# Differential attention in quads of four query tiles: stationary values, score matmuls of height 64, routing masks on GpSimd

## The chip, the cores and the metric

One core of one Trainium2 chip runs the whole kernel. Its engines are TensorE (PE, with its weight loads as PEld), VectorE (DVE), ScalarE (ACT), GpSimd (POOL) and SyncE (SP, which issues most DMAs). The metric is the device time of one execution in microseconds. Before the change it is 3913.83 us, the median of 3 runs (3909.44 to 3914.09).

## The reference

`x` has 8 batches of 1024 tokens with 512 features, in float32. One transformer layer is computed:

```
q, k, v = x @ wq.T, x @ wk.T, x @ wv.T     # 4 heads, each 2 x 64 for q and k, 128 for v
q, k    = rope(q), rope(k)
probs   = softmax(q k^T / 128**-0.5)       # divided by SCALING, for both subs of a head
diff    = probs[sub 0] - lam * probs[sub 1]
attn    = rms_norm(diff @ v) * subln_weight
x       = layernorm(x + attn @ wout.T)
scores  = softmax(x @ gate_w.T); top 6 of 64 experts, 128 places in each
x       = layernorm(x + routed experts + shared expert)
```

All products stay close to float32: an operand is split into a high and a low float32r part, and a product is taken as high·high + high·low + low·high.

## The kernel before, in words

Four stages run one after another: `project` (q, k, v and rope), `attend`, `experts`, `finish`. Only `attend` is touched.

`attend` walks over 256 steps: 8 batches of 32, in a batch 4 heads (outer) and 8 tiles of 128 queries (inner). A step works on 128 queries of one head against all 1024 keys. Each engine has its own program for a step (`pe_turns`, `act_turns`, `dve_turns`), written out by hand for the 32 steps of a batch: batch 0 by itself, batches 1 to 7 as a loop, and then a tail. The engines meet by semaphores alone, so the order of the work is the order in which these functions issue it. A result is taken up one or more steps later, by fixed lags:

- Scores (PE, L496 and L497): q's two parts lie above each other on 128 rows, and are multiplied with k_hi and then k_lo: 8 matmuls 512 wide into `ps_s0` and `ps_s1`, one per sub. Sub 0 waits for its exponential of the step before (`exp_done[0]`), sub 1 for its own, four matmuls later.
- Row maxima of the two subs (DVE, L709), their exponentials (ACT, L627), a weight from the row sums (DVE L658), and one step later the difference of the two (DVE, L666).
- Two steps later: 8 transposes of the difference into `ps_t` (PE, L507), a copy to `diff_hi` (ACT, L583), and the low part: its first half on DVE (L672), its second half by a matmul with the negative identity into the same `ps_t` (PE, L535) and a copy (ACT, L602).
- Three steps later the values: 16 matmuls 256 wide (L525, L526). Parts of the difference are stationary and [v_hi | v_lo] moves, into `ps_o`. ACT copies one half out (L599), DVE adds the other (L642) into `raw`, ACT sums its squares (L609).

The loads of the next head are issued by SP: 12 DMAs for q and k every 8 steps, and one for v.

Beside these steps the output of the previous batch is worked off, one tile of 128 tokens per four steps, in four pieces: piece 0 normalises and transposes the heads (POOL L780 to L790, PE L549, ACT L593, DVE L677), piece 1 multiplies with `wout` (12 matmuls 512 wide) and adds x (DVE L684 to L689, then POOL L798 to L803), piece 2 normalises and transposes the result (ACT L575, PE L560, ACT L587, DVE L692), and piece 3 takes the gate's 12 matmuls 64 wide. The routing of a tile runs one tile later: `dve_route` (L711) finds the top 6, their hits over 64 experts (`hit`, 128 x 6 x 64), the mask (a reduction of `hit`, L742, and L745), the place in an expert's list (PE L541 and L542, POOL `hit_pos` L814, DVE L754) and the slot (L757 to L767). POOL then scatters (token, gate) pairs by 6 indirect DMAs (L820) and waits for them before the next tile (L824). After the last batch, a tail of 32 turns works off the 8 tiles of batch 7.

## Time and profile before

| | |
|---|---|
| median of 3 runs | 3913.83 us |
| profiled execution, span | 4009.9 us |
| first to last attention row maximum, with its tail | about 600 to 2564 us |
| busy, whole span: PE | 3462.3 us (86%) |
| DVE | 2606.1 us (65%) |
| ACT | 1993.6 us (50%) |
| POOL | 1442.9 us (36%) |

The profiled execution's own time is its span; it stands 2.5% above the median of the runs without a profile. Busy shares are averages over four stages with different limits, so what the change is worth is read from the attention stage alone. In the listings, a row's first number is the start in us, the second the duration in us; matmuls are pipelined, so what one costs is the distance to the start of the next. A bracket at the end of a row gives the idle time before it and what ended it.

### The profile page before, as it was taken

Reading aid. Unit: us, or ns where it says so; the run is one execution under the profiler, and the core shown is the slowest. Engines: PE = TensorE matmul, PEld = TensorE weight load, DVE = VectorE, ACT = ScalarE, POOL = GpSimd, SP = SyncE. Lnnn points to the kernel's source line nnn. Section 1 sums busy time; section 2 is a strip of 40 time slices with the busy share of each in tenths; the row PEclk is TensorE's granted clock in tenths of the full one; section 3 lists DMA queues with packets and bytes.
Section 4 is the critical chain, followed back from the end, with each engine's and each line's share of the span. In section 5 each row is a group of like instructions: output and inputs, shape, how many; then the busy total and the mean of one; then the engine's idle time right before and its main releaser. Section 6 shows DMA issues by size and latency. Waiting matters only on the chain. (4 is left out here: it accounts for less than half of the span.)

```text
span 4009.9 us, 61177 instructions
## 1 busy us (share of the span) xinstructions
PE 3462.3 (86%) x18948; PEld 2965.3 (74%) x18948; DVE 2606.1 (65%) x4553; ACT 1993.6 (50%) x3642; POOL 1442.9 (36%) x1496
## 2 busy tenths in 40 slices
PE   8999969998989989898888985299999999999990
PEld 7888859777777777777777774178887788878870
DVE  6777759888878878888887884244444444444434
ACT  2222228766666666666666661144444344444434
POOL 0000000344343433343443435344454545554442
PEclk9999989999999999999999996599999999999995
DMA  6666675434443433443442421255555555555548
GB/s 241 226 229 225 220 219 115 105 91 104 103 102 88 116 89 87 115 98 78 114 101 78 116 67 48 96 161 153 150 166 166 151 152 156 162 168 144 151 126 342
DMA packets 287215, 563.59 MB, mean 141 GB/s; under 512 B 35744, under 2 KB 102880, under 8 KB 282352
## 3 DMA queue, kind: packets, MB, share of 16 engines
q1 hardware_dynamic: 248624, 493.24, 40.7%
q0 software_dynamic: 36032, 50.60, 7.1%
q10 hardware_dynamic: 2304, 16.78, 1.0%
q8 instruction: 108, 1.77, 0.2%
q14 instruction: 147, 1.20, 0.1%
HBM read 375.19 MB, written 185.54 MB: 140 GB/s over the span
## 5 line engine op out<-in xcount | busy, mean ns | idle before, releaser
L709 DVE TENSOR_REDUCE att_neg_max<-att_ps_s 128x1 f32<-128x1024 f32 x512 | 623.1, 1217 | 181.2 <-PE att_ps_s L497 138.8
L627 ACT ACTIVATE att_prob<-att_ps_s,att_neg_max 128x1024 f32<-128x1024 f32 x512 | 573.6, 1120 | 326.0 <-DVE att_neg_max L709 274.9
L525 PE MATMUL att_ps_o<-att_v,att_diff_hi 128*128 128x256 f32 x2048 | 523.2, 293 | 17.8 <-issue 9.2
L526 PE MATMUL att_ps_o<-att_v,att_diff_lo 128*128 128x256 f32 x2048 | 502.3, 283 | 0.0
L496 PE MATMUL att_ps_s<-att_k_hi,att_q 128*128 128x512 f32 x1024 | 432.6, 423 | 78.0 <-issue 46.0
L1040 POOL TENSOR_TENSOR exp_w_lo<-exp_w_raw,exp_w_hi 128x2816 fp32r<-128x2816 f32 x63 | 401.5, 6373 | 272.9 <-ACT exp_w_hi L1031 272.9
L820 POOL DMA_INDIRECT slots<-att_entry,att_slot x390 | 398.7, 1022 | 248.0 <-DVE att_token L767 131.7
L497 PE MATMUL att_ps_s<-att_k_lo,att_q 128*128 128x512 f32 x1024 | 427.1, 417 | 0.0
L525 PEld LDWEIGHTS att_ps_o<-att_v,att_diff_hi 128*128 128x128 f32 x2048 | 391.9, 191 | 23.9 <-issue 23.4
L526 PEld LDWEIGHTS att_ps_o<-att_v,att_diff_lo 128*128 128x128 f32 x2048 | 393.0, 192 | 0.0
L666 DVE SCALAR_TENSOR_TENSOR att_diff<-att_prob,att_weight 128x1024 f32<-128x1024 f32 x256 | 328.0, 1281 | 5.1
L583 ACT CAST att_diff_hi<-att_ps_t 128x1024 fp32r<-128x1024 f32 x256 | 257.5, 1006 | 101.1 <-remote 94.7
L496 PEld LDWEIGHTS att_ps_s<-att_k_hi,att_q 128*128 128x128 f32 x1024 | 205.0, 200 | 136.4 <-issue 77.8
L507 PEld LDWEIGHTS att_ps_t<-att_ident,att_diff 128*128 128x128 f32 x2048 | 253.7, 148 | 59.2 <-issue 19.7
L507 PE MATMUL att_ps_t<-att_ident,att_diff 128*128 128x128 f32 x2048 | 282.3, 284 | 13.1 <-DVE att_diff L666 6.2
L76 PE MATMUL exp_ps_ab<-exp_x_t_hi,exp_sw_hi 128*128 128x512 f32 x704 | 282.4, 401 | 0.0
L798 POOL TENSOR_TENSOR att_var_eps<-att_mean_var,att_eps_col 128x1 f32<-128x1 f32 x64 | 12.0, 187 | 743.8 <-DVE att_mean_var L689 743.8
L78 PE MATMUL exp_ps_ab<-exp_x_t_hi,exp_sw_lo 128*128 128x512 f32 x704 | 275.5, 391 | 0.0
L77 PE MATMUL exp_ps_ab<-exp_x_t_lo,exp_sw_hi 128*128 128x512 f32 x704 | 275.0, 391 | 0.0
L497 PEld LDWEIGHTS att_ps_s<-att_k_lo,att_q 128*128 128x128 f32 x1024 | 206.7, 202 | 43.6
L1200 DVE TENSOR_TENSOR exp_hid<-exp_ps_ab,exp_silu 128x512 f32<-128x512 f32 x80 | 55.1, 688 | 255.0 <-ACT exp_silu L1169 255.0
L76 PE MATMUL proj_ps_qk<-proj_x_hi,proj_wqk_hi 128*128 128x512 f32 x512 | 200.0, 391 | 14.6 <-DVE proj_wqk_lo L211 14.6
(216 smaller groups left out, 8735.3 us busy)
## 6 DMA issues: line engine op xcount, KB each, us to landing
exp_w_raw<-in_w_t SPq DMA_DIRECT2D x64, 1408.0 KB
att_q<-q_parts SPq DMA_DIRECT2D x132, 256.0 KB
att_k_hi<-k_parts SPq DMA_DIRECT2D x132, 256.0 KB
att_k_lo<-k_parts SPq DMA_DIRECT2D x132, 256.0 KB
att_v<-v_parts SPq DMA_DIRECT2D x33, 1024.0 KB
v_parts<-proj_v_out SPq DMA_DIRECT2D x64, 512.0 KB, 3.4
exp_w_raw<-in_w_t SPq DMA_DIRECT2D x64, 512.0 KB, 3.9
proj_x_raw<-in_x_t SPq DMA_DIRECT2D x17, 1024.0 KB, 7.1
```

The source lines that it names most:

```text
L76: nc.tensor.matmul(out, lhs[0], rhs[0], start=first, stop=False)
L78: return nc.tensor.matmul(out, lhs[1], rhs[0], start=False, stop=last)
L496: nc.tensor.matmul(ps_s[s][:, cols], q_buf[h % 2][:, s, q_cols], k_hi[h % 2][:, s, cols], start=True, stop=False)
L497: last = nc.tensor.matmul(ps_s[s][:, cols], q_buf[h % 2][:, s, q_cols], k_lo[h % 2][:, s, cols], start=False, stop=True)
L507: last = nc.tensor.matmul(ps_t[:, t, :], diff[jl % 2][:, t * P : t * P + P], ident[:], is_transpose=True, start=t <= TILES // 2, stop=t < ...
L525: nc.tensor.matmul(ps_o[:, 0 : 2 * VD], diff_hi[i][:, t, :], v_buf[h % 2][:, t, :], start=t == 0, stop=False)
L526: last = nc.tensor.matmul(ps_o[:, 0 : 2 * VD], diff_lo[i][:, t, :], v_buf[h % 2][:, t, :], start=False, stop=t == TILES - 1)
L627: nc.scalar.activation(prob[s][i][:], ps_s[s][:], ACT.Exp, bias=neg_max[:, s, i : i + 1], accum_out=total).then_inc(exp_done[s], 1)
L666: nc.vector.scalar_tensor_tensor(diff[i][:], prob[1][i][:], weight2[:, i : i + 1], prob[0][i][:], ALU.mult, ALU.add).then_inc(diff_done, 1)
L709: nc.vector.tensor_reduce(neg_max[:, s, i : i + 1], ps_s[s][:], AX.X, ALU.max, negate=True).then_inc(max_done[s], 1)
L820: nc.gpsimd.indirect_dma_start(slots, bass.IndirectOffsetOnAxis(ap=slot[:, c : c + 1], axis=0), entry[:, c, :], None, bounds_check=EXPERTS ...
L1040: engine.tensor_tensor(w13[1][:], w13_raw[:], w13[0][:].bitcast(F32), ALU.subtract).then_inc(w13_lo_done, 1)
```

## The change

The unit of attention becomes a quad: four steps, that is 512 queries of one head. A batch has 8 quads: the query half is the outer loop, the head the inner.

- Scores: 12 matmuls on 64 rows each (L532) take the place of 8 on 128 rows. The subs lie on rows 0 to 63 and 64 to 127 and alternate from matmul to matmul, each into its own `ps_s`. Both exponentials of the step before are waited for ahead of the first.
- Values: once per quad instead of once per step. Parts of v are stationary, 512 queries of the difference move: 24 matmuls 512 wide, in three of the four steps (`VALUE_TILES`: 12, 9 and 3). The result is transposed: ACT copies it out (L586), PE transposes it back (L500), ACT copies it into `raw` (L616). The copy L599 and the addition L642 are gone.
- The first half of the low part of a step stays on DVE but stands ahead of the row maxima of a later step; PE's identity matmul and ACT's copy of the second half are one step later too.
- Routing: the top 6 are found in the exponentials, not the quotients; the multiplication L721, the reduction L742, L745, and L757 to L767 leave DVE. POOL makes the mask by three additions over `hit` and computes the slots, 11 small operations per tile more. Four sets of slots and entries let POOL wait for a scatter four tiles later.
- Output: a tile begins 24 steps after its first step, so that 2 of a batch's 8 tiles run inside the same batch and 6 in the next; the tail holds 6 tiles, in 31 turns.
- Loads: q and k come per quad (8 DMAs, 1.5 MB), v per quad (1 MB, in the same quad): 0.625 MB per step where it was 0.5.

```diff
-                    for s in range(2):
-                        if not (first and jl == 0):
-                            pe.wait_ge(exp_done[s], j)
-                        for half in range(2):
...
-                            nc.tensor.matmul(ps_s[s][:, cols], q_buf[h % 2][:, s, q_cols], k_hi[h % 2][:, s, cols], start=True, stop=False)
-                            last = nc.tensor.matmul(ps_s[s][:, cols], q_buf[h % 2][:, s, q_cols], k_lo[h % 2][:, s, cols], start=False, stop=True)
+            for s in range(2):
+                wait_past(pe, exp_done[s], j)
+            for half in range(2):
+                cols = slice(half * CHUNK, half * CHUNK + CHUNK)
+                for m, (q_part, k_part) in enumerate(((0, 0), (0, 1), (1, 0))):
+                    for s in range(2):
+                        rows = slice(s * HALF, s * HALF + HALF)
+                        last = nc.tensor.matmul(ps_s[s][:, cols], q_buf[q % 2][rows, q_part, q_cols], k_buf[q % 2][rows, k_part, cols], start=m == 0, stop=m == 2)
...
-                    for t in range(TILES):
-                        nc.tensor.matmul(ps_o[:, 0 : 2 * VD], diff_hi[i][:, t, :], v_buf[h % 2][:, t, :], start=t == 0, stop=False)
-                        last = nc.tensor.matmul(ps_o[:, 0 : 2 * VD], diff_lo[i][:, t, :], v_buf[h % 2][:, t, :], start=False, stop=t == TILES - 1)
+                    for c in VALUE_TILES[i]:
+                        last = split_product(
+                            nc, ps_o[:], (v_buf[q % 2][:, c, 0:VD], v_buf[q % 2][:, c, VD:]),
+                            (diff_hi[q % 2][:, c, :], diff_lo[q % 2][:, c, :]), c == 0, c == TILES - 1)
...
-                    nc.vector.tensor_reduce(mask_f[:], hit[:].rearrange("p k e -> p e k"), AX.X, ALU.add).then_inc(route_step, 1)
...
-            pool.wait_ge(scattered, DMA * TOPK * (n + 2))
-            pool.sem_inc(entry_free, 1)
...
+            nc.gpsimd.tensor_copy(chosen[par][:], top_idx[:, 0:TOPK]).then_inc(chosen_done, 1)
+            nc.gpsimd.tensor_tensor(hit3[:], hit[:, 0 : TOPK // 2, :], hit[:, TOPK // 2 :, :], ALU.add).then_inc(hit_step, 1)
+            nc.gpsimd.tensor_tensor(hit2[:], hit3[:, 0, :], hit3[:, 1, :], ALU.add).then_inc(hit_step, 1)
+            nc.gpsimd.tensor_tensor(mask[:], hit2[:], hit3[:, 2, :], ALU.add).then_inc(mask_done, 1)
...
+            nc.gpsimd.tensor_scalar(over[:], pos_k[:], float(CAP), BIG, ALU.is_ge, ALU.mult).then_inc(slot_step, 1)
+            nc.gpsimd.tensor_scalar(first_slot[:], chosen[par][:], float(CAP), None, ALU.mult).then_inc(slot_step, 1)
+            nc.gpsimd.tensor_copy(entry[four][:, :, 0], token[:].to_broadcast([P, TOPK])).then_inc(token_done, 1)
+            nc.gpsimd.tensor_tensor(slot_f[:], first_slot[:], pos_k[:], ALU.add).then_inc(slot_step, 1)
+            nc.gpsimd.tensor_scalar(token[:], token[:], float(P), None, ALU.add).then_inc(token_done, 1)
+            nc.gpsimd.tensor_tensor(slot_sum[:], slot_f[:], over[:], ALU.add).then_inc(slot_step, 1)
+            nc.gpsimd.tensor_copy(slot[four][:], slot_sum[:]).then_inc(slot_done, 1)
```

What PE issues in the third step of four (piece 2) in the loop over batches, before: the scores, 8 transposes of the difference, 4 transposes of the normalised rows (`att_x`), and the values of one step (16 matmuls, of which two rows stand here).

```order
L496 MATMUL att_ps_s<-att_k_hi,att_q 128x512 [waits att_exp_done0]
L497 MATMUL att_ps_s<-att_k_lo,att_q 128x512
...
L496 MATMUL att_ps_s<-att_k_hi,att_q 128x512 [waits att_exp_done1]
L497 MATMUL att_ps_s<-att_k_lo,att_q 128x512
...
L507 MATMUL att_ps_t<-att_ident,att_diff 128x128 [waits att_lo2_done,att_lo_done,att_diff_done]
L507 MATMUL att_ps_t<-att_ident,att_diff 128x128 x7
...
L560 MATMUL att_ps_m<-att_ident,att_x_0 128x128 [waits att_x1_done]
L560 MATMUL att_ps_m<-att_ident,att_x_0 128x128 x3
L525 MATMUL att_ps_o<-att_v,att_diff_hi 128x256 [waits att_raw_done,att_lo2_done,att_lo_done]
L526 MATMUL att_ps_o<-att_v,att_diff_lo 128x256
```

The same piece after the change: 12 score matmuls behind one wait for both exponentials, the identity matmul of the step (L479), which stood at the end of the step, now ahead of the transposes (L492), and the first 12 of the quad's 24 value matmuls. The four transposes of the rows have moved to piece 3.

```order
L532 MATMUL att_ps_s<-att_k,att_q 128x512 [waits att_exp_done1,att_exp_done0]
L532 MATMUL att_ps_s<-att_k,att_q 128x512 x11
L479 MATMUL att_ps_t<-att_diff_hi,att_neg_ident 128x512 [waits att_lo2_done,att_hi_done]
L492 MATMUL att_ps_t<-att_ident,att_diff 128x128 [waits att_lo2_done,att_lo_done,att_diff_done]
L492 MATMUL att_ps_t<-att_ident,att_diff 128x128 x7
L506 ISA
L76 MATMUL att_ps_o<-att_diff_hi,att_v 128x512 [waits att_v_in1,att_lo2_done,att_raw_done,att_lo_done,att_hi_done]
L77 MATMUL att_ps_o<-att_diff_lo,att_v 128x512
L78 MATMUL att_ps_o<-att_diff_hi,att_v 128x512
```

What DVE issues from the end of piece 0 to the second row maximum of piece 1, before: the low part of the heads (L677), `hit`, the first row maximum, the addition into `raw`, the mask's reduction and the mask (L742, L745), the second row maximum (both L709).

```order
L677 TENSOR_TENSOR att_heads_t_lo<-att_ps_m,att_heads_t_hi 128x512 [waits att_at_hi_done]
...
L736 TENSOR_TENSOR att_hit<-att_iota,att_chosen 128x384 [waits att_route_step]
...
L709 TENSOR_REDUCE att_neg_max<-att_ps_s 128x1 [waits att_s_done0]
...
L642 TENSOR_TENSOR att_raw<-att_ps_o,att_cross_sum 128x128
...
L742 TENSOR_REDUCE att_mask_f<-att_hit 128x64 [waits att_route_step]
L651 RECIPROCAL att_mass_inv<-att_mass 128x1 [waits att_exp_done1]
...
L745 TENSOR_SCALAR att_mask<-att_mask_f,att_valid 128x64 [waits att_route_step]
L709 TENSOR_REDUCE att_neg_max<-att_ps_s 128x1 [waits att_s_done1]
```

The same stretch after the change: the low part of the difference (L655), the low part of the heads, the reciprocal, and then the two row maxima one behind the other, weight and difference. `raw` and the mask have left DVE.

```order
L655 TENSOR_TENSOR att_diff_lo<-att_ps_t,att_diff_hi 128x4x128 [waits att_hi_done]
...
L658 TENSOR_TENSOR att_heads_t_lo<-att_ps_m,att_heads_t_hi 128x512 [waits att_at_hi_done]
L664 RECIPROCAL att_mass_inv<-att_mass 128x1 [waits att_exp_done1]
...
L739 TENSOR_REDUCE att_neg_max<-att_ps_s 128x1 [waits att_s_done0]
L739 TENSOR_REDUCE att_neg_max<-att_ps_s 128x1 [waits att_s_done1]
L680 SCALAR_TENSOR_TENSOR att_weight<-att_mass_inv,att_mass,att_neg_lam 128x1 [waits att_inv_done]
L686 SCALAR_TENSOR_TENSOR att_diff<-att_prob,att_weight 128x1024 [waits att_t_done,att_weight_done]
```

## Rows read from the trace of the kernel before

**Rows 1.** Busy time by engine (instructions), granted PE clock, DMA share, GB/s, three stretches

```profile
600.00:720.00 120.00, 120.00 (x808) 108.73 (x807) 113.13 (x172) 101.99 (x221) 2.65 (x5) 1.00 0.47 108
735.00:2390.00 1655.00, 1467.70 (x9260) 1275.74 (x9258) 1374.71 (x2919) 1071.01 (x2288) 664.93 (x894) 0.95 0.40 98
2390.00:2564.00 174.00, 84.97 (x341) 67.50 (x340) 71.98 (x223) 25.44 (x61) 93.92 (x135) 0.63 0.11 35
```

**Rows 2.** Timeline of DVE, one quad of steps in the loop over batches

```profile
1544.01 1.23 DVE L709 TENSOR_REDUCE att_neg_max<-att_ps_s 128x1 f32<-128x1024 f32 x1 [0.86 <-PE att_ps_s L497]
...
1562.47 0.69 DVE L672 TENSOR_TENSOR att_diff_lo<-att_ps_t,att_diff_hi 128x512 fp32r<-128x512 f32 x1 [0.88 <-ACT att_diff_hi L583]
...
1564.06 0.69 DVE L677 TENSOR_TENSOR att_heads_t_lo<-att_ps_m,att_heads_t_hi 128x512 fp32r<-128x512 f32 x1 [0.82 <-ACT att_heads_t_hi L593]
...
1570.70 0.68 DVE L684 TENSOR_TENSOR att_summed<-att_ps_m,att_x_in 128x512 f32<-128x512 f32 x1
...
1572.34 1.22 DVE L709 TENSOR_REDUCE att_neg_max<-att_ps_s 128x1 f32<-128x1024 f32 x1
```

**Rows 3.** Timeline of ACT in the same quad

```profile
1561.42 1.01 ACT L583 CAST att_diff_hi<-att_ps_t 128x1024 fp32r<-128x1024 f32 x1 [1.85 <-remote]
...
1563.43 0.59 ACT L593 CAST att_heads_t_hi<-att_ps_m 128x512 fp32r<-128x512 f32 x1
```

**Rows 4.** Timeline of PE in the same quad, the identity matmul

```profile
1562.49 0.50 PE L535 MATMUL att_ps_t<-att_diff_hi,att_neg_ident 128*128 128x512 f32 x1 [1.77 <-ACT att_diff_hi L583]
```

**Rows 5.** Timeline of PE, one step of batch 0, without output work

```profile
665.02 0.39 PE L496 MATMUL att_ps_s<-att_k_hi,att_q 128*128 128x512 f32 x1
...
666.87 1.03 PE L507 MATMUL att_ps_t<-att_ident,att_diff 128*128 128x128 f32 x8
667.72 0.36 PE L525 MATMUL att_ps_o<-att_v,att_diff_hi 128*128 128x256 f32 x1
667.91 0.28 PE L526 MATMUL att_ps_o<-att_v,att_diff_lo 128*128 128x256 f32 x1
...
669.69 0.40 PE L535 MATMUL att_ps_t<-att_diff_hi,att_neg_ident 128*128 128x512 f32 x1
```

**Rows 6.** Timeline of DVE, the same step of batch 0

```profile
666.15 1.23 DVE L709 TENSOR_REDUCE att_neg_max<-att_ps_s 128x1 f32<-128x1024 f32 x1 [0.25 <-PE att_ps_s L497]
...
667.55 1.20 DVE L709 TENSOR_REDUCE att_neg_max<-att_ps_s 128x1 f32<-128x1024 f32 x1
668.68 0.21 DVE L658 SCALAR_TENSOR_TENSOR att_weight<-att_mass_inv,att_mass,att_neg_lam 128x1 f32<-128x1 f32 x1
668.92 1.28 DVE L666 SCALAR_TENSOR_TENSOR att_diff<-att_prob,att_weight 128x1024 f32<-128x1024 f32 x1
670.12 0.68 DVE L672 TENSOR_TENSOR att_diff_lo<-att_ps_t,att_diff_hi 128x512 fp32r<-128x512 f32 x1
671.05 1.23 DVE L709 TENSOR_REDUCE att_neg_max<-att_ps_s 128x1 f32<-128x1024 f32 x1 [0.25 <-PE att_ps_s L497]
```

**Rows 7.** Timeline of ACT, the same step of batch 0

```profile
667.41 1.12 ACT L627 ACTIVATE att_prob<-att_ps_s,att_neg_max 128x1024 f32<-128x1024 f32 x1 [0.75 <-DVE att_neg_max L709]
...
668.51 1.00 ACT L583 CAST att_diff_hi<-att_ps_t 128x1024 fp32r<-128x1024 f32 x1
669.40 1.13 ACT L627 ACTIVATE att_prob<-att_ps_s,att_neg_max 128x1024 f32<-128x1024 f32 x1
```

**Rows 8.** Timeline of PE, first matmul of a batch in the loop (seven such, alike)

```profile
1204.34 0.79 PE L496 MATMUL att_ps_s<-att_k_hi,att_q 128*128 128x512 f32 x1 [8.44 <-issue]
```

**Rows 9.** Groups by line, POOL: count | busy us, mean ns | idle before, releaser

```profile
L820 POOL DMA_INDIRECT slots<-att_entry,att_slot x390 | 398.7, 1022 | 248.0 <-DVE att_token L767 131.7 <-issue 116.3
...
L814 POOL TENSOR_TENSOR att_hit_pos<-att_hit,att_pos 128x384 f32<-128x384 f32 x65 | 65.0, 1000 | 27.1 <-DVE att_pos L705 26.7
...
L803 POOL TENSOR_TENSOR att_shift<-att_neg_mean,att_rstd 128x1 f32<-128x1 f32 x64 | 12.3, 192 | 5.0
```

**Rows 10.** Waits from 540 to 600 us: total us, times, longest us

```profile
PE att_ps_s L496 <- DMA att_k_lo<-k_parts: 29.3, 1, 29.3
```

More of the change, by code:

```diff
@@ new lines, in attend, with turns, live, quad @@
+        ROUTE_STEPS, HIT_STEPS, SLOT_STEPS, RMS_STEPS, LN_STEPS = 4, 3, 4, 4, 3
+        SCATTER = DMA * TOPK
+        TILES_ALL = TOKENS // P
+        def turns(mode):
+            return range(SLOT - QT + 1 if mode == "last" else STEPS)
+        def live(mode, jl, lag):
+            return jl >= lag if mode == "first" else jl < lag if mode == "last" else True
+        def quad(b, jl, lag):
+            return QUADS * b + (jl - lag) // QT, (jl - lag) // QT % QUADS
+        def tile(b, jl, lag):
+            at = (jl - lag) // QT
+            return TILES * b + at, at % TILES, TILES // 2 * b + at // 2
@@ new lines, in pe_turn_heads, with pe_product @@
+        def pe_turn_heads(pe, b, jl):
+            n, _, _ = tile(b, jl, OUT)
+            pe.wait_ge(normed_done, n + 1)
+            wait_past(pe, score_done, n)
+            for h in range(HEADS):
+                last = nc.tensor.transpose(ps_m[:, h * P : h * P + P], normed[:, h, :], ident[:])
+            last.then_inc(at_done, 1)
+        def pe_product(pe, b, jl):
+            n, _, _ = tile(b, jl, OUT)
+            pe.wait_ge(weight_step, 3)
+            pe.wait_ge(at_lo_done, n + 1)
+            for e in range(KD):
+                last = split_product(nc, ps_m[:], (heads_t[0][:, e, :], heads_t[1][:, e, :]), (wo[0][:, e, :], wo[1][:, e, :]), e == 0, e == KD - 1)
+            last.then_inc(y_done, 1)
@@ new lines, in pe_turn_x1, with pe_gate @@
+        def pe_turn_x1(pe, b, jl):
+            n, k, _ = tile(b, jl, OUT)
+            pe.wait_ge(sum_done, n + 1)
+            pe.wait_ge(x1_done, n + 1)
+            for c in range(KD):
+                last = nc.tensor.transpose(ps_m[:, c * P : c * P + P], x1_buf[k % 2][:, c * P : c * P + P], ident[:])
+            last.then_inc(xt_done, 1)
+        def pe_gate(pe, b, jl, mode):
+            n, _, _ = tile(b, jl, GATE)
+            if live(mode, jl, PLACE):
+                pe.wait_ge(mask_done, n)
+                pe.wait_ge(seen_done, n)
+                if live(mode, jl, GATE):
+                    pe.wait_ge(xt_lo_done, n + 1)
+                else:
+                    pe.wait_ge(score_done, n)
+                nc.tensor.matmul(ps_m[:, POS], before[:], mask[:], start=True, stop=False)
+                nc.tensor.matmul(ps_m[:, POS], ones[:], mask_seen[:], start=False, stop=True).then_inc(pos_done, 1)
+            if live(mode, jl, GATE):
@@ new lines, in dve_turns @@
+        def dve_turns(dve, b, mode):
+            for jl in turns(mode):
+                piece = jl % QT
+                n, k, pair = tile(b, jl, OUT)
+                if live(mode, jl, LOW):
+                    _, q = quad(b, jl, LOW)
+                    t = (jl - LOW) % QT
+                    own = (slice(None), slice(0, HALF_TILES), slice(t * P, t * P + P))
+                    dve.wait_ge(hi_done, STEPS * b + jl - LOW + 1)
+                    nc.vector.tensor_tensor(diff_lo[q % 2][own], ps_t[:, 0:HALF_TILES, :], diff_hi[q % 2][own].bitcast(F32), ALU.subtract).then_inc(lo_done, 1)
+                if piece == 1 and live(mode, jl, OUT):
@@ new lines, in dve_turns @@
+                if piece == 2 and live(mode, jl, ROUTE):
+                    dve_route(dve, b, jl, 0)
+                if live(mode, jl, 0):
+                    row_max(dve, b, jl, 0)
+                if piece == 2 and live(mode, jl, ROUTE):
+                    dve_route(dve, b, jl, 1)
+                if live(mode, jl, 0):
+                    row_max(dve, b, jl, 1)
+                if piece == 0 and live(mode, jl, PLACE):
+                    read_positions(dve, tile(b, jl, PLACE)[0], live(mode, jl, GATE))
@@ new lines, in dve_turns @@
+                if piece == 2 and live(mode, jl, ROUTE):
+                    dve_route(dve, b, jl, 2)
+                if live(mode, jl, DIFF):
+                    dve.wait_ge(weight_done, j + 1)
+                    wait_past(dve, t_done, j - 1)
+                    nc.vector.scalar_tensor_tensor(diff[i][:], prob[1][i][:], weight2[:, i : i + 1], prob[0][i][:], ALU.mult, ALU.add).then_inc(diff_done, 1)
+                if piece == 1 and live(mode, jl, OUT):
+                    dve.wait_ge(y_done, n + 1)
+                    dve.wait_ge(x_loaded[k % 2], DMA * (pair + 1))
+                    wait_past(dve, x1_done, n)
```

692 lines of the change are left out of this document (309 added, 383 removed).

## The prediction

> **What bounds the kernel now.** The busy times by stretch come first [rows 1]. From 600 to 720 us, where batch 0 runs without output work, PE is busy 120.00 of 120 us at a clock of 1.00: there PE is the bound. In the loop over batches (735 to 2390 us) PE is busy 1467.70 of 1655 us and DVE 1374.71, so neither is full: the steps are held by a ring of waits. In the tail PE is busy for half of 174 us and the clock falls to 0.63.
>
> The DVE timeline then gives the length of a quad in the loop: from the row maximum at 1544.01 to that at 1572.34 is 28.33 us, 7.08 per step [rows 2]. Inside it every engine waits for another: DVE 0.88 us for `diff_hi`, 0.82 us for the heads' high part [rows 2], PE 1.77 us for the same `diff_hi` [rows 4]. A step of batch 0 takes 671.05 - 666.15 = 4.90 us [rows 6], 19.6 per quad.
>
> **Prices.** On PE [rows 5]: 8 score matmuls from 665.02 to 666.87 are 1.85 us, 0.231 each for 512 columns. Eight transposes are 0.85. The 256-wide value matmuls are (669.69 - 667.91)/15 = 0.119 each, 1.97 for 16 with the first. After the transposes the first matmul took 0.19 to the next, 0.08 more than the others. On DVE [rows 6]: a row maximum 1.13 to the next instruction, the weight 0.24, the difference 1.20, and the next maximum begins 0.25 after PE's end. On ACT an exponential starts 667.41 - 666.15 = 1.26 after the start of its maximum, takes 1.10, and `diff_hi` takes 0.89 [rows 6, 7]. From ACT's `diff_hi` to DVE's low part is 1.05, from the heads' high part to the low part 0.63 [rows 2, 3]. A subtraction of 512 columns is 0.69 long [rows 2], of which I count 0.61, as the maxima (1.20 long) count 1.13. Adding x with the normalisation's sums is 1572.34 - 1570.70 = 1.64 [rows 2].
>
> **The unknown price: matmuls of height 64.** No row shows one. If the two halves of the array work side by side, 12 matmuls take the time of 6, 6 x 0.231 = 1.39 us; one behind the other they take 2.77. Each step now changes height twice; the nearest row for such a change is the 0.08 after the transposes [rows 5]. I take S = 1.39 + 2 x 0.08, about 1.6 us, since the pairs lie on different rows and in different PSUM tiles, and keep 1.39 and 2.93 as ends. The Trainium skill, "TensorEngine Tiling (Array Packing)", Key Properties, speaks against the change: a switch of the tiling mode drains the engine. By that rule a drain costs what a matmul runs past its successor's start, estimated from the rows as 0.39 - 0.23 = 0.16 us, S would be 1.71, and the sum 20 us later; no row here shows a switch. The same skill, "TensorE: Matmul & The Clock Gate", Part 3, gives 3.07 times for four tiles where four would be ideal; estimated by that share S would be 1.8 and the sum about 25 us later, and no run here shows it.
>
> **The steps after.** I walk from one first row maximum (time 0) to the next. The second maximum starts at 1.13, its exponential at 2.39 and ends at 3.49; 0.25 later PE may begin scores, since both exponentials are waited for, and 0.25 after them comes the next maximum: 3.75 + 1.6 + 0.25 = 5.6. This is what a step costs with nothing in it. DVE alone (two maxima, weight, difference, low part, reciprocal) is 4.4.
> - Piece 0: ACT goes on with the score exponential, `diff_hi` (0.89), a square and the heads' high part, which starts at 5.0 (the two short ones have 64 and 128 columns: 0.3 each, estimated as a third of `diff_hi`'s 1024); DVE's heads' low part (0.63 later, 0.61 long) now stands ahead of the next maximum. 6.3 us.
> - Piece 1: DVE in order: 1.13 + 1.13 + 0.24 + 1.20 + 1.64 + 0.61, then the reciprocals and the top-8 search (0.3, estimated from the weight's 0.24) ahead of the next maximum. 6.3 us; the 12 product matmuls on PE (2.77) lie beside it.
> - Piece 2: PE waits for ACT's copy of the second low half (at 0.95: identity matmul, hand-over, copy), then transposes 0.85, 12 value matmuls 2.77, then the next scores 1.6 and the hand-over: 6.4 us.
> - Piece 3: 0.95 + 0.85 + 9 x 0.231 + 1.6 + 0.25 = 5.7 us. The four transposes of the rows lie in PE's wait for the copy.
>
> That is 24.7 us per quad for 28.33. What pays for it: values fall from 4 x 1.97 to 24 x 0.231 = 5.5 us per quad, scores from 7.4 to 6.4, and the addition into `raw` and the mask work leave DVE. What is given back: the ring through both exponentials, 5.6 us, is longer than the 4.9 of a plain step now, because sub 0 can no longer start alone.
>
> **The sum**, against the profiled execution's 4009.9 us:
> - 56 quads in the loop, 28.33 - 24.7 = 3.63 each: -203.
> - Batch 0: 6 quads without output at 5.6 + 5.6 + 6.4 + 5.7 = 23.3 for 19.6, +22; 2 quads now with output at 24.7, +10.
> - The tail has 6 tiles for 8: 174/8 = 21.8 each [rows 1], so -43 at most; 11 small operations more on POOL per tile give back some 0.25 x 11 x 6 = 17 and a longer last chain a little. -20.
> - The start: PE waits 29.3 us for k [rows 10]; the first load is half the size, but all of DVE's setup is now waited for too. Between 0 and -10; -4.
> - POOL: 7 slot operations now stand between the normalisation of one tile and the scatters (6 x 1.02 us and their issue [rows 9]), and the exponential of a batch's steps 3 and 19 waits for a normalisation that ends about a step earlier. No row prices that; between 0 and +60, I take +35, since POOL's loop over batches now starts at another time than the other engines' loops, whose start costs PE 8.44 us [rows 8]. PE's own stall stays.
> - More loads: 0.625 MB per step for 0.5 at a DMA share of 0.40 [rows 1], over shorter steps some 0.55: covered by the whole quad that they run ahead. Were that cover gone, PE would wait at a quad's start. 0.
>
> -203 + 32 - 20 - 4 + 35 = -160: 3850 us in the profile. Its ratio to the median of the runs is 3913.83/4009.9 = 0.976, so about **3758 us**. The lowest that the bounds allow: S = 1.39 (two pieces bound by PE, 0.2 each, 56 quads: -22), no POOL loss (-35), a full gain in the tail (-20): 3773, by the ratio 3683. With S = 2.0 in its place it is near 3820.
>
> **The rivals.**
> - The halves run one after the other: S = 2.93, and every piece is bound by PE: 3.75 + 2.93 + 0.25 = 6.9, then 7.2, 7.5 and 6.8: 28.4 per quad, no gain in the loop (+4), batch 0 +69 (6 x 8.5 + 2 x 8.8), tail and start -24, POOL +10: +59, 4069, by the ratio **3971**, slower. The place is the score block of every step, the price 1.33 us; from S = 2.57 on the change loses. For it: no row shows two matmuls at once. Against: different rows, different PSUM tiles, strict alternation. Chance 0.14.
> - The pairs overlap in part, their weight loads showing between them: 6 x (0.231 + 0.12) and the switches, S = 2.2. Quads 26.1 (-125), batch 0 +50, the rest as above: -74, **3842**. In rows of before, PE loads weights for 108.73 of 120 us beside matmuls that fill all 120 [rows 1], which speaks against it. Chance 0.12.
> - POOL becomes the bound. It is busy 664.93 us in 1655 [rows 1], 11.4 per quad; the 11 operations are 0.19 us if they cost like `shift`, 1.0 if like `hit_pos` [rows 9], and wait on each other and on DVE and PE in a chain (hits, mask, positions, slots). At the high price, with scatters behind the normalisation, a tile takes 27.5 us: -46 in the loop, +32 in batch 0, +6 elsewhere: -8, **3906**. Chance 0.12.
>
> **How the numbers follow.** The forecast has 0.62. A measurement of this kernel can tell about 0.2% from no change, 8 us. Faster are the forecast, the overlap in part and half of POOL's case, less a few hundredths: 0.79. Slower: the halves in a row and some of POOL's case: 0.15. Within 0.2%: the rest, 0.06. The range takes in the bounds of the forecast, the partial overlap and the lower half of POOL's case: 3685 to 3905. The forecast's own range is 3685 to 3820.
>
> **What would show it.** Right: pairs of L532 start within a few hundredths of a microsecond and the block of 12 takes 1.4 to 1.8 us; the DVE distance between first maxima of quads is 24 to 26 us; the plain steps of batch 0 are longer than before, 5.6 us, with DVE idle behind PE; the tail is 15 to 40 us shorter. Wrong: score matmuls 0.23 apart all through (halves in a row); waits of exponentials for `normed` or of PE for `mask` that grow through a batch (POOL); PE waiting for q, k or v at quads' starts (loads).

## The result and the profile after

The changed kernel takes **3775.7 us**, the median of 4 runs (3772.4 to 3796.15), where the kernel before had 3913.96 beside it (4 runs). The ratio is 0.9658, with a 95% interval of 0.9631 to 0.9684: 138 us, or 3.4%, faster. The forecast was 3758, the range 3685 to 3905. Timed again on another occasion the change has the ratio 0.9682 (0.9646 to 0.9718), so two measurements of the same kernel differ by about 10 us.

The stretches of the changed kernel that answer to [rows 1]: batch 0 from 640 us on (without output work up to 713 us, then with it), the loop over batches, the tail.

```profile
640.00:760.00 120.00, 100.78 (x615) 74.08 (x614) 97.28 (x137) 91.21 (x179) 13.32 (x27) 1.00 0.47 123
762.00:2186.00 1424.00, 1300.64 (x8147) 983.29 (x8146) 1248.51 (x2180) 1093.05 (x2175) 879.09 (x1498) 1.00 0.52 135
2186.00:2340.00 154.00, 69.23 (x296) 54.22 (x295) 40.85 (x114) 27.81 (x70) 107.41 (x204) 0.65 0.11 36
```

PE is no longer full in batch 0 (100.78 of 120 us; in the stretch of [rows 1], which has no output work in it, it was 120.00 of 120), and the tail has shrunk from the last row maximum on to 154 us.

PE in a step of batch 0, as in [rows 5]:

```profile
641.18 1.66 PE L532 MATMUL att_ps_s<-att_k,att_q 64*128 64x512 f32 x12
642.77 0.49 PE L479 MATMUL att_ps_t<-att_diff_hi,att_neg_ident 128*128 128x512 f32 x1
644.03 1.06 PE L492 MATMUL att_ps_t<-att_ident,att_diff 128*128 128x128 f32 x8 [0.77 <-ACT att_diff_lo L591]
```

The block of 12 matmuls of height 64 takes 642.77 - 641.18 = 1.59 us; 1.6 was forecast. Taken singly, the two matmuls of a pair start 0.002 to 0.005 us apart and the pairs 0.23 us (the first two pairs 0.335), which is the sign that the prediction named. Behind the identity matmul PE stands idle for 0.77 us, until ACT has copied the second low half.

DVE in a quad of the loop, as in [rows 2] (the row maxima with "x2" are both subs, one behind the other):

```profile
1396.47 2.35 DVE L739 TENSOR_REDUCE att_neg_max<-att_ps_s 128x1 f32<-128x1024 f32 x2 [0.91 <-PE att_ps_s L532]
...
1403.06 2.34 DVE L739 TENSOR_REDUCE att_neg_max<-att_ps_s 128x1 f32<-128x1024 f32 x2
...
1408.64 0.69 DVE L658 TENSOR_TENSOR att_heads_t_lo<-att_ps_m,att_heads_t_hi 128x512 fp32r<-128x512 f32 x1
...
1409.34 2.36 DVE L739 TENSOR_REDUCE att_neg_max<-att_ps_s 128x1 f32<-128x1024 f32 x2
1411.61 0.21 DVE L680 SCALAR_TENSOR_TENSOR att_weight<-att_mass_inv,att_mass,att_neg_lam 128x1 f32<-128x1 f32 x1
...
1415.57 1.21 DVE L739 TENSOR_REDUCE att_neg_max<-att_ps_s 128x1 f32<-128x1024 f32 x1
...
1422.03 2.36 DVE L739 TENSOR_REDUCE att_neg_max<-att_ps_s 128x1 f32<-128x1024 f32 x2 [0.86 <-PE att_ps_s L532]
```

From first maximum to first maximum: piece 3 6.59 (this one with a wait for `normed`, below; 5.93 in most quads), piece 0 6.28, piece 1 6.23, piece 2 6.46. Without such a wait a quad is 24.9 us. Forecast were 6.3, 6.3, 6.4 and 5.7, together 24.7. The heads' low part stands directly ahead of piece 1's first maximum, as in the walk. In batch 0 the quads take 23.35 us (medians of the steps 5.4, 5.4, 6.6 and 5.9), forecast 23.3. The sum is closer than its parts, which were forecast as 5.6, 5.6, 6.4 and 5.7.

The start of two batches on PE, which answers to [rows 8]:

```profile
1168.25 2.86 PE L532 MATMUL att_ps_s<-att_k,att_q 64*128 64x512 f32 x12 [2.05 <-issue]
...
1373.91 1.66 PE L532 MATMUL att_ps_s<-att_k,att_q 64*128 64x512 f32 x12 [2.50 <-issue]
```

The stall there is 1.9 to 2.5 us in six batches and absent in the first of the loop, where 8.44 had been counted on, and a batch takes 1373.91 - 1168.25 = 205.7 us. In the kernel before, the seven starts were not as alike as [rows 8] has them: none in the first batch of the loop, 4.90 us in the second, 7.67 to 8.45 us in the other five.

### The profile page after: what moved, and what is told of

The parts are those of the page before. It is cut to its first block and busy times, and to the rows that moved or that the text cites. A ratio compares the mean times of both kernels' runs of the same rounds, so it can differ in the third digit from the quotient of the medians.

```text
span 3772.2 us, 58211 instructions
## 1 busy us (share of the span) xinstructions
PE 3272.1 (87%) x17666; PEld 2628.6 (70%) x17666; DVE 2437.2 (65%) x3685; ACT 2021.2 (54%) x3514; POOL 1684.5 (45%) x2191
## 5 line engine op out<-in xcount | busy, mean ns | idle before, releaser
L739 DVE TENSOR_REDUCE att_neg_max<-att_ps_s 128x1 f32<-128x1024 f32 x512 | 606.0, 1216 | 80.9 <-PE att_ps_s L532 76.3
L532 PE MATMUL att_ps_s<-att_k,att_q 64*128 64x512 f32 x3072 | 436.2, 416 | 63.0 <-ACT att_prob L644 26.2
L532 PEld LDWEIGHTS att_ps_s<-att_k,att_q 64*128 64x128 f32 x3072 | 281.5, 189 | 176.2 <-issue 133.2
L492 PE MATMUL att_ps_t<-att_ident,att_diff 128*128 128x128 f32 x2048 | 275.0, 278 | 80.8 <-ACT att_diff_lo L591 80.5
L492 PEld LDWEIGHTS att_ps_t<-att_ident,att_diff 128*128 128x128 f32 x2048 | 225.9, 141 | 124.3 <-issue 116.7
L591 ACT CAST att_diff_lo<-att_ps_t 128x512 fp32r<-128x512 f32 x256 | 150.2, 587 | 246.5 <-PE att_ps_t L479 246.4
L655 DVE TENSOR_TENSOR att_diff_lo<-att_ps_t,att_diff_hi 128x512 fp32r<-128x512 f32 x256 | 175.0, 684 | 91.3 <-ACT att_diff_hi L612 66.4
L76 PE MATMUL att_ps_o<-att_diff_hi,att_v 128*128 128x512 f32 x512 | 217.7, 425 | 0.9 <-DVE att_diff_lo L655 0.9
L1244 POOL DMA_INDIRECT total<-exp_ye,exp_rows x64 | 102.8, 1607 | 237.4 <-ACT exp_ye L1139 234.8
L1189 DVE TENSOR_TENSOR exp_hid_lo<-exp_hid,exp_hid_hi 128x512 fp32r<-128x512 f32 x80 | 167.8, 2097 | 56.1 <-ACT exp_hid_hi L1156 56.1
L1152 ACT ACTIVATE exp_silu<-exp_ps_ab 128x512 f32<-128x512 f32 x96 | 57.4, 598 | 268.6 <-PE exp_ps_ab L78 268.6
```

The source lines that it names most:

```text
L76: nc.tensor.matmul(out, lhs[0], rhs[0], start=first, stop=False)
L492: last = nc.tensor.matmul(ps_t[:, c, :], diff[jl % 2][:, c * P : c * P + P], ident[:], is_transpose=True, start=c <= HALF_TILES, stop=c < ...
L532: last = nc.tensor.matmul(ps_s[s][:, cols], q_buf[q % 2][rows, q_part, q_cols], k_buf[q % 2][rows, k_part, cols], start=m == 0, stop=m == 2)
L655: nc.vector.tensor_tensor(diff_lo[q % 2][own], ps_t[:, 0:HALF_TILES, :], diff_hi[q % 2][own].bitcast(F32), ALU.subtract).then_inc(lo_done, 1)
L739: nc.vector.tensor_reduce(neg_max[:, s, i : i + 1], ps_s[s][:], AX.X, ALU.max, negate=True).then_inc(max_done[s], 1)
```

## The experiments

All runs are kernels derived from the changed one, except the first. "Steps" are distances of first row maxima on DVE, and medians over the loop.

### The kernel before, profiled again

No edit.

> The kernel before, unchanged, profiled a second time. Its first profile had a span of 4009.9 us where its timed runs had 3914. Theory: those 96 us lay in the attention loop of that one execution (batches of 236 to 243 us), so a profile that agrees with the runs has a span near 3912 and batches of about 225 to 228 us, with project, tail and experts as they were. Rival: the excess belongs to every profile of this kernel, or is spread over all stages: then the batches are again 236 us or more, or project and experts are shorter by 2 to 3%.

It took 3913.6 us, and its span was 3911.9. PE at the start of two batches, then the loop and the tail by stretch:

```profile
1179.12 0.79 PE L496 MATMUL att_ps_s<-att_k_hi,att_q 128*128 128x512 f32 x1 [5.43 <-issue]
...
1404.66 0.79 PE L496 MATMUL att_ps_s<-att_k_hi,att_q 128*128 128x512 f32 x1 [5.92 <-issue]
```

```profile
730.00:2296.00 1566.00, 1435.86 (x9248) 1269.87 (x9247) 1368.06 (x2915) 1067.86 (x2282) 664.77 (x891) 0.96 0.42 104
2296.00:2473.00 177.00, 88.30 (x383) 70.79 (x382) 76.91 (x233) 30.05 (x72) 97.06 (x137) 0.64 0.12 36
```

A batch takes 225.5 us here, and 236.3 in the first profile [rows 8]. The loop from its first to its last maximum is 1567.0 us for 1655.2, and everything else agrees to 10 us (batch 0 159.8 and 159.9, tail 177.1 and 180.7, the rest 1438.3 and 1443.8). So the first profile's excess of 98 us lay almost wholly in the attention loop, as this theory said. Why that execution's steps settled into a longer rhythm was not tried.

With this profile the change can be told term by term (the tail ends at the first matmul of the experts):

| | before, 2nd profile | after | difference | forecast |
|---|---|---|---|---|
| first row maximum at | 569.7 | 565.3 | -4.4 | -4 |
| batch 0 | 159.8 | 197.2 | +37.4 | +32 |
| loop, to the last maximum | 1567.0 | 1423.4 | -143.6 | -203 + 35 |
| tail | 177.1 | 154.6 | -22.5 | -20 |
| experts and finish | 1438.3 | 1431.7 | -6.6 | 0 |
| span | 3911.9 | 3772.2 | -139.7 | -160 |

### The change again

No edit; the measure beside which the next two ran.

> The changed kernel again, as the measure for the runs beside it. Both theories: about 3776 us, ratio to before 0.966; score blocks of 12 matmuls 1.59 us, quads in the loop 24.9 us.

3785.65 us, ratio 0.9682. The terms are the same (loop 1426.7, tail 155.6, batch 0 197.4).

### Do the two halves of the array work at once?

```diff
-                        rows = slice(s * HALF, s * HALF + HALF)
+                        rows = slice(0, HALF)
```

> Both subs take rows 0 to 63 of q and k, so no two neighbouring score matmuls lie on different rows; the number, size and order of the instructions stay (sub 1 gets the scores of sub 0: that part of the computation is changed). Theory (the two halves of the array work at once): the block of 12 grows from 1.59 to 2.8 to 2.9 us, all four steps become bound by PE, a quad takes 28.0 to 28.5 us instead of 24.9, batch 0's quads 27.7 instead of 23.3: 56 x 3.4 + 8 x 4.4 = about 225 us longer, 4000 us. Rival (64 rows are cheaper for another reason, such as fewer rows to load or to stream): nothing changes, 3776 us.

4164.4 us, 379 more than the change. PE in batch 0:

```profile
703.84 3.02 PE L532 MATMUL att_ps_s<-att_k,att_q 64*128 64x512 f32 x12
706.78 0.49 PE L479 MATMUL att_ps_t<-att_diff_hi,att_neg_ident 128*128 128x512 f32 x1
```

The block takes 706.78 - 703.84 = 2.94 us for 1.59, with nothing altered but the rows. So neighbouring matmuls on different rows do run at once. This block changes height twice as well and stands 2.94 - 12 x 0.231 = 0.17 us above the bare distances; of the 0.20 us that the change's block has above 6 x 0.231, nearly all thus goes to its two changes of height. The steps were underestimated: 7.41, 7.44, 8.00 and 7.30, 30.2 per quad and not 28.0 to 28.5. Pieces 0 and 1 are bound by PE too, at 7.4. The forecast's first rival, priced at 3971, would have cost some 4160 by this run.

### Is the height of 64 where the gain is?

```diff
-            for s in range(2):
-                wait_past(pe, exp_done[s], j)
-            for half in range(2):
...
+            for s in range(2):
+                wait_past(pe, exp_done[s], j)
+                for half in range(2):
+                    cols = slice(half * CHUNK, half * CHUNK + CHUNK)
+                    for m in range(2):
+                        last = nc.tensor.matmul(ps_s[s][:, cols], q_buf[q % 2][:, 0, q_cols], k_buf[q % 2][:, m, cols], start=m == 0, stop=m == 1)
+                last.then_inc(s_done[s], 1)
```

> The score block in its old form inside the changed kernel: 8 matmuls on 128 rows, sub 0 waiting for its own exponential only and released after its four (the loads stay as they are, so the products are not those of the reference: q's rows are multiplied with k's as they lie, which changes the scores). Theory (the steps are a ring of waits, in which a shorter block is paid for by a later first maximum): the block takes 1.85 us, the plain steps of batch 0 fall from 5.4 to 4.9 us, pieces 0 and 1 of the loop stay at 6.3 and 6.2, pieces 2 and 3 change by less than 0.3 each: 3755 to 3795 us. Rival (the height of 64 is where the gain comes from, through PE's busy time): 0.26 us more in each of 256 steps, 3840 us or more.

3784.96 us, ratio 0.9680 (0.9641 to 0.9720), beside 0.9682 for the change: no difference. PE and DVE in batch 0:

```profile
650.42 1.98 PE L530 MATMUL att_ps_s<-att_k,att_q 128*128 128x512 f32 x8
652.24 0.40 PE L479 MATMUL att_ps_t<-att_diff_hi,att_neg_ident 128*128 128x512 f32 x1
```

```profile
657.08 2.34 DVE L736 TENSOR_REDUCE att_neg_max<-att_ps_s 128x1 f32<-128x1024 f32 x2
...
662.27 2.34 DVE L736 TENSOR_REDUCE att_neg_max<-att_ps_s 128x1 f32<-128x1024 f32 x2
```

The block is longer (652.24 - 650.42 = 1.82), the plain step shorter (662.27 - 657.08 = 5.19, for 5.4; 4.9 was expected), since sub 0's maximum need not wait for the whole block. Batch 0 gains 16 us. Some 11 of them lie in its first seven steps (35 us for 46), in which the granted clock was 0.98 already from 570 to 580 us; in the change it was 0.50 there.

The loop gives them back (1446.8 us for 1423.4), but not in its ordinary steps: pieces 0 to 3 are 6.54, 6.22, 5.92 and 6.05 for 6.30, 6.24, 6.45 and 5.93, which is 24.7 us a quad for 24.9. It loses them where a batch starts:

```profile
1154.68 1.41 PE L530 MATMUL att_ps_s<-att_k,att_q 128*128 128x512 f32 x5 [2.04 <-issue]
1159.01 1.44 PE L530 MATMUL att_ps_s<-att_k,att_q 128*128 128x512 f32 x3 [2.91 <-issue]
```

```profile
1160.00:1165.00 5.00, 5.00 (x25) 4.48 (x24) 2.58 (x6) 3.20 (x7) 1.96 (x2) 0.50 0.03 5
```

PE stands once ahead of the batch's first block and a second time within it, the 5 us that follow run at a granted clock of 0.50, and the batch's first step takes 11.2 to 12.6 us in six batches, where the change has 6.4 to 6.8: some 31 us. Why PE stands there a second time was not tried. Another 6 us lie in longer waits for `normed` (piece 3 of 7.0 to 7.2 us in 14 steps, for 6.6). So the equal totals are a balance of unlike parts. The edit also changes two things, the height and the order (sub by sub), which were not tried one by one. But an ordinary quad is no slower at full height, so in this kernel's order of steps the shorter block as the change has it earns nothing over this one.

### Is PE's time on the values where the gain is?

```diff
+                        nc.tensor.matmul(ps_o[:], v_buf[q % 2][:, c, 0:VD], diff_hi[q % 2][:, c, :], start=c == 0, stop=False)
                         last = split_product(
...
-                            (diff_hi[q % 2][:, c, :], diff_lo[q % 2][:, c, :]), c == 0, c == TILES - 1)
+                            (diff_hi[q % 2][:, c, :], diff_lo[q % 2][:, c, :]), False, c == TILES - 1)
```

> Each chunk's product of the two high parts is issued twice, 32 value matmuls per quad for 24, 7.4 us of PE, near the 7.9 that four steps had before (the values come out wrong by that product). Theory (what the change gains in the loop is mostly PE's time on values, since pieces 2 and 3 are bound by PE): piece 2 grows by 0.9, piece 3 by 0.7, piece 0 by 0 to 0.2: 100 us more in all, 3870 to 3890 us, so most of the gain is gone. Rival (the gain is in DVE's relief and the new order of the steps, with PE's time beside it): under 30 us more.

3864.2 us (one run; 3870 to 3890 had been expected), beside 3914.1 for the kernel before on the same chip: 0.987. It is 79 and 88 us above the two measurements of the change, so well over half of the 138 us is gone. DVE, from piece 2 to piece 0:

```profile
1246.47 1.21 DVE L740 TENSOR_REDUCE att_neg_max<-att_ps_s 128x1 f32<-128x1024 f32 x1
...
1253.80 2.36 DVE L740 TENSOR_REDUCE att_neg_max<-att_ps_s 128x1 f32<-128x1024 f32 x2 [1.73 <-PE att_ps_s L533]
...
1260.43 2.36 DVE L740 TENSOR_REDUCE att_neg_max<-att_ps_s 128x1 f32<-128x1024 f32 x2 [0.85 <-PE att_ps_s L533]
```

Piece 2 takes 7.33 and piece 3 6.63; pieces 0 and 1 stay at 6.30 and 6.24. Each grows by what PE was given, four matmuls in piece 2 (0.92) and three in piece 3 (0.69); the one in piece 0 is hidden.

### Is it the masks' move off DVE?

```diff
-            nc.gpsimd.tensor_tensor(hit3[:], hit[:, 0 : TOPK // 2, :], hit[:, TOPK // 2 :, :], ALU.add).then_inc(hit_step, 1)
...
+                    nc.vector.tensor_reduce(mask_f[:], hit[:].rearrange("p k e -> p e k"), AX.X, ALU.add).then_inc(hit_step, 1)
...
+                    nc.vector.tensor_copy(mask[:], mask_f[:]).then_inc(mask_done, 1)
```

> The mask goes back to DVE: in piece 3 one reduction over the hits (0.83 us by its row of before) and one copy to bf16 (0.2), ahead of the low part of the rows; POOL loses its three additions. Theory (each step has its own bound; piece 3 is bound by PE, DVE has about 0.8 us to spare there): step 3 grows from 5.93 to 6.1 to 6.3 us, the other three stay, 10 to 25 us more in all: ratio to before 0.969 to 0.974. Rival (DVE's load is what holds every step, and the masks' move is the main gain): 1.0 us for each of 64 tiles, 64 us more, ratio 0.984.

3777.45 us, ratio 0.9647 (0.9626 to 0.9669): no slower than the change, less than the theory allowed, and the rival's 64 us are out. DVE in piece 3:

```profile
1218.11 2.36 DVE L745 TENSOR_REDUCE att_neg_max<-att_ps_s 128x1 f32<-128x1024 f32 x2 [0.88 <-PE att_ps_s L531]
...
1221.83 0.84 DVE L704 TENSOR_REDUCE att_mask_f<-att_hit 128x64 f32<-128x384 f32 x1
1222.70 0.20 DVE L707 CAST att_mask<-att_mask_f 128x64 bf16<-128x64 f32 x1
...
1224.08 1.21 DVE L745 TENSOR_REDUCE att_neg_max<-att_ps_s 128x1 f32<-128x1024 f32 x1
```

The mask fits in where DVE waited: piece 3 is 1224.08 - 1218.11 = 5.97 us. In the kernel before it stood elsewhere, in piece 1 between the two maxima, and the slots, which left DVE too, stay on POOL here; so the run shows that DVE can have the mask for nothing in this place, not that its old place cost nothing. What it costs is paid by POOL's relief: ACT's wait for `normed` is gone. That wait in the change and here, from 780 to 1980 us (total, times, longest):

```profile
ACT att_prob L644 <- POOL att_normed L754: 14.4, 12, 1.2
```

```profile
ACT att_prob L643 <- POOL att_normed L760: 1.0, 4, 0.2
```

### Two small costs: the cold start and the wait for `normed`

```diff
+                for _ in range(90):
+                    nc.tensor.matmul(ps_m[:, 0:P], neg_ident[:], neg_ident[:], start=True, stop=True)
                 pe.wait_ge(setup_dve, SETUP_DVE)
...
```

> PE is given idle work at the start of attention: 90 matmuls of 128 columns while it waits for the setup, and 8 more in each of steps 1 to 5 (their sums go to a PSUM tile that nobody reads). Theory (the first seven steps take 6.67 us where later ones take 5.4 because PE's granted clock stays at half after its idle time, and PE is never busy enough in the ring to get it back before 610 us): the granted clock is full from the first steps on, these steps take 5.4 to 5.9 us, 6 to 10 us less in all. Rival (these steps are slow by the loads of k, v and the weights that run at the same time): no change, or a few us more.

3789.55 us, ratio 0.9678 (0.9656 to 0.9700): no gain. Two stretches of this run, and the same of the change:

```profile
560.00:570.00 10.00, 10.00 (x49) 10.00 (x49) 1.16 (x8) 0.20 (x1) 2.88 (x1) 0.50 1.06 302
570.00:580.00 10.00, 6.15 (x29) 4.93 (x30) 2.52 (x3) 2.33 (x4) 0.72 (x1) 0.67 0.56 143
```

```profile
560.00:570.00 10.00, 3.91 (x16) 2.86 (x18) 3.68 (x11) 2.54 (x5) 3.60 (x1) 0.50 1.07 301
570.00:580.00 10.00, 6.26 (x29) 4.50 (x26) 5.21 (x7) 2.45 (x5) 0.00 (x0) 0.50 0.52 135
```

The 49 matmuls in the first stretch took 0.2 us each, so the 90 lasted to 573 us and put the first maximum off from 565.3 to 575.5; and though PE was busy for 10.00 of 10 us, the granted clock stayed at 0.50. The first two steps were 6.67 us again. The start is slow because of the clock, as far as the rows go (in the run at full height, with 0.98 in the second stretch, the first three steps took 4.63, 4.37 and 5.19 us), but idle work in this form does not mend it, and what would is open.

```diff
...
-                if early >= 1:
-                    pool_choose(pool, n - 1, (k - 1) % 2)
                 if k < TILES - 1:
                     par, t = (k + 1) // QT, (k + 1) % QT
...
+                if early >= 1:
+                    pool_choose(pool, n - 1, (k - 1) % 2)
...
```

> POOL normalises the next tile's heads ahead of the mask of the last one, so `normed` comes 3 to 4 us earlier and the mask 2 to 3 us later. Theory (the exponentials of steps 3 and 19 of each batch wait 0.7 to 1.2 us for `normed`, 14 times): these steps fall from 6.6 to 5.9 us, about 10 us less. Rival (POOL's order only moves the wait: PE waits for the later mask ahead of the gate's matmuls in piece 0): step 0 grows by more than 0.2 us, 10 us or more slower.

3781.06 us, ratio 0.9656 (0.9631 to 0.9681): the same as the change. The wait did go:

```profile
ACT att_prob L644 <- POOL att_normed L754: 1.7, 7, 0.2
```

But DVE's small weight operation, 0.21 us, lasted 0.9 to 1.4 us in 48 of 188 steps, each time beside POOL's `normed` or, as here, `hit_pos`:

```profile
1025.53 1.33 DVE L680 SCALAR_TENSOR_TENSOR att_weight<-att_mass_inv,att_mass,att_neg_lam 128x1 f32<-128x1 f32 x1
```

```profile
1025.81 1.03 POOL L788 TENSOR_TENSOR att_hit_pos<-att_hit,att_pos 128x384 f32<-128x384 f32 x1
```

On average over the loop piece 3 fell from 6.51 to 6.29 us and piece 1 rose from 6.23 to 6.45, which gave the gain back. Both edits together:

> The idle work of the warm start and the earlier normalisation together. If both theories hold, 16 to 20 us less than the change: ratio to before 0.961 to 0.963; by the rivals the ratio stays at 0.966 to 0.970.

3791.55 us, 0.9692 (0.9674 to 0.9710): no gain either, and the first maximum comes at 576.2 us, 11 us late.

### PE's idle 0.77 us, and where the gain of filling it went

```diff
+                i = (jl - VALUE) % QT
+                if i < len(VALUE_TILES) and EARLY[i] and live(mode, jl, VALUE):
+                    pe_values(pe, b, jl, i, VALUE_TILES[i][: EARLY[i]])
                 if live(mode, jl, TURN):
...
```

`EARLY` is (1, 1, 0), and `pe_values` holds the loop that stood behind the transposes; the wait for `lo2_done` moves to chunk 4, the first that needs it.

> PE issues the first three value matmuls of pieces 2 and 3 ahead of the transposes instead of behind them, in the 0.77 us in which it waits for ACT's copy of the low half. Theory (pieces 2 and 3 are bound by PE's chain from one first maximum to the next, and this wait lies in it; the later transposes cost nothing, since ACT is at its exponentials until 3.5 us): piece 2 falls from 6.45 to 5.8 us, where DVE holds it, piece 3 from 5.93 to 5.4 to 5.6, batch 0 likewise: 60 to 75 us less than the change, ratio to before 0.947 to 0.951. Rival (the wait is the ring's slack and returns elsewhere, since the transposes end later): within 10 us of the change, ratio 0.964 to 0.969.

3768.49 us, ratio 0.9633 (0.9609 to 0.9657): much less than expected, though pieces 2 and 3 fell to 5.71 and 5.70 and batch 0 by 9 us. Piece 1 had grown to some 7.35 in 35 of 56 quads, and the loop as a whole took 1424.5 us for 1423.4. DVE in such a piece, and POOL at the same time:

```profile
1220.99 2.36 DVE L747 TENSOR_REDUCE att_neg_max<-att_ps_s 128x1 f32<-128x1024 f32 x2
1223.26 1.31 DVE L688 SCALAR_TENSOR_TENSOR att_weight<-att_mass_inv,att_mass,att_neg_lam 128x1 f32<-128x1 f32 x1
1224.61 1.29 DVE L694 SCALAR_TENSOR_TENSOR att_diff<-att_prob,att_weight 128x1024 f32<-128x1024 f32 x1
...
1228.34 1.20 DVE L747 TENSOR_REDUCE att_neg_max<-att_ps_s 128x1 f32<-128x1024 f32 x1
```

```profile
1223.53 1.02 POOL L796 TENSOR_TENSOR att_hit_pos<-att_hit,att_pos 128x384 f32<-128x384 f32 x1
```

The weight starts at 1223.26, and the next operation at 1224.61; `hit_pos` on POOL ran from 1223.53 to 1224.55. In the change `hit_pos` begins about 1.3 us after piece 1's first maximum, under the row maxima, and the weight takes 0.21 us (1411.61 above).

ACT's heads ahead of its square, in addition:

> The same, and ACT copies the heads' high part of piece 0 ahead of the square instead of behind it. Theory (piece 0 is held by the chain score exponential, heads' transposes, heads' high part on ACT, low part on DVE ahead of the next maximum): piece 0 falls from 6.3 to 6.05, another 10 to 15 us, ratio 0.944 to 0.947. Rival (the heads' transposes on PE end too late for it): piece 0 stays at 6.3.

3770.32 us, ratio 0.9634; piece 0 stayed at 6.27, as its rival had it. PE's transposes of the heads wait for the score exponential and end too late.

### A version that beats both

The earlier value matmuls, and the mask on DVE (the edits of both).

> The earlier value matmuls of e8 together with e4's mask on DVE. In e8 piece 2 and 3 fell by 0.7 and 0.2 us, but piece 1 grew to 7.35 in two quads of three: POOL's `hit_pos` (1.02 us) had slid from 1.3 to 2.5 us after piece 1's first maximum, and DVE's weight, 0.21 us otherwise, stood there for 1.35 us until it ended. Theory (that stall ate the gain): with the mask off POOL, `hit_pos` comes some 4 us earlier, in piece 0, piece 1 is back at 6.24, piece 2 5.75, piece 3 about 6.0 with the mask on DVE, and the wait for `normed` is gone: 40 to 60 us less than the change, ratio to before 0.950 to 0.956. Rival (the gain of e8 was the ring's slack and is gone whatever POOL does): ratio 0.962 to 0.966.

**3718.77 us**, ratio 0.9511 (0.9494 to 0.9527): 57 us less than the change, 195 less than the kernel before, inside what was expected. DVE from piece 0 to piece 3, and POOL's `hit_pos`:

```profile
1203.00 2.34 DVE L753 TENSOR_REDUCE att_neg_max<-att_ps_s 128x1 f32<-128x1024 f32 x2
...
1209.28 2.35 DVE L753 TENSOR_REDUCE att_neg_max<-att_ps_s 128x1 f32<-128x1024 f32 x2
1211.55 0.21 DVE L687 SCALAR_TENSOR_TENSOR att_weight<-att_mass_inv,att_mass,att_neg_lam 128x1 f32<-128x1 f32 x1
...
1215.52 1.21 DVE L753 TENSOR_REDUCE att_neg_max<-att_ps_s 128x1 f32<-128x1024 f32 x1
...
1221.29 2.36 DVE L753 TENSOR_REDUCE att_neg_max<-att_ps_s 128x1 f32<-128x1024 f32 x2 [0.17 <-PE att_ps_s L539]
```

```profile
1210.56 1.05 POOL L802 TENSOR_TENSOR att_hit_pos<-att_hit,att_pos 128x384 f32<-128x384 f32 x1
```

`hit_pos` now falls under piece 1's maxima (1209.28) or into piece 0; the weight is 0.21 us in every step of the stretch, and the steps are 6.28, 6.24, 5.78 and 5.98. Of the 46 us that the loop is shorter than with the earlier matmuls alone, 38 lie in piece 1 (6.26 us on average for 6.94). So what ate the gain of the earlier matmuls was, for the most part, the place of POOL's operation: with it moved, the gain is there.

## Why the prediction was right

**The walk held.** The block of 12 was forecast at 1.6 us (1.59), the pieces at 6.3, 6.3, 6.4 and 5.7 (6.30, 6.24, 6.45, 5.93), batch 0's quads at 23.3 (23.35), the start at -4 (-4.4), the tail at -20 (-22.5). Not all of this is merit. The 0.16 us in the block was the price of another change, after transposes; the -4 was a choice within wide bounds; and the tail came out right by other parts than those forecast. Its two tiles fewer save 37 us, at some 18 each, and its end, from the last tile's variance on POOL to the first matmul of the experts, takes 49.3 us for 34.3. The 11 operations more on POOL, counted at 17 us, lengthened no tile: POOL's cycle in that tail is 17.2 to 18.7 us, where it was 17.2 to 19.8.

```profile
2219.37 0.19 POOL L762 TENSOR_TENSOR att_var_eps<-att_mean_var,att_eps_col 128x1 f32<-128x1 f32 x1 [0.40 <-DVE att_mean_var L697]
...
2236.59 0.19 POOL L762 TENSOR_TENSOR att_var_eps<-att_mean_var,att_eps_col 128x1 f32<-128x1 f32 x1 [0.20 <-DVE att_mean_var L697]
```

Here 2236.59 - 2219.37 = 17.2. The longer ring of the plain steps was there (5.4, forecast 5.6). Batch 0 cost 5 us more than its +32: its first seven steps took 6.53 to 6.67 us, while the granted clock was 0.50 (up to 590 us) and then 0.67 and 0.74 (up to 610).

**The step that was off is the loop's base.** "56 quads in the loop, 28.33 - 24.7 = 3.63 each: -203" took its first number from one execution whose loop was 88 us longer than that of the second profile. The ratio of 0.976 was laid over the whole sum, so that it shrank the gain only from 160 to 156 us, where the excess belonged to this one term. From the second profile a quad of before is about 27.5 us ((225.5 less some 6 for the start of a batch)/8), and 56 x (27.5 - 24.9) = 146. Two other sizes were off: POOL's +35 was some +10 (12 waits for `normed` in 1200 us are some 14 in the loop, and each makes piece 3 6.59 us for 5.93), and "PE's own stall stays" missed that a batch's start got cheaper: a batch's last step is 9.6 us for 12.2, an ordinary one of that piece 5.9 for 6.3, some 13 us over the loop. -146 + 10 - 13 is -149, for the -144 measured. That the total still lies 18 us from the forecast is in part luck: of the 57 us too much in the loop, POOL's share, 25 us too dear, and the cheaper starts, which nobody had counted, made good two thirds. A warning was in the data: the profile stood 2.5% above runs that agreed to 0.1%.

**What pays was only half right.** The prediction named three sources. The values are shown in so far as the changed kernel loses 79 to 88 us when it is given a third more of their matmuls; that PE's time on values bounded the kernel before was not tried. The score block at height 64 is worth nothing over one at full height, sub by sub: in the plain steps the first maximum comes later, which takes back more than PE gains (5.4 us for 5.19). The walk contained that ring, but the sentence on scores "from 7.4 to 6.4" did not draw the conclusion. The mask on POOL is worth nothing over a mask on DVE in piece 3; its old place in piece 1, the slots and the addition into `raw` were not tried alone.

**The rivals.** One half after the other is ruled out by the block of 2.94 us on equal rows; the partial overlap by 1.59, which also lies below both estimates that the prediction made from the Trainium skill, 1.71 (drain at a change of height) and 1.8 (the measured share for four tiles). A rest of 0.17 to 0.20 us for both changes of height is what the runs show. (The sum of the partial overlap has a slip, on which nothing hangs: with the forecast's other terms, -125 + 50 - 20 - 4 + 35 is -64 and 3851, not -74 and 3842.) POOL did not become the bound in the loop: it is busy 879.09 of 1424 us. But it can hold DVE, which no rival had.

## What to carry to other kernels

When the time of a profiled execution differs from runs that agree among themselves, find the stage that differs, or take a second profile, before any term is counted from it. A step that is a ring of waits is priced by walking from one anchor to the next through every engine's order; what an engine is relieved of counts only in the steps that it bounds. And when an edit shortens a step but not the kernel, look at what slid: an operation of another engine may now lie on top of one that it blocks.
